# Five dense layers and a layer norm on eight cores: first loads in halves, more warm-up matmuls, and the second layer's splits spread over the first drains

## The chip, the cores and the metric

The kernel runs on the 8 cores of one Trainium2 chip, two dies of four cores. Each core takes 256 of the 2048 rows and reads all the weights; the cores do not talk to one another. The metric is the time of one execution in microseconds (us) on the device, of the slowest core.

## The reference, cut to what matters

x is 2048 x 1024; every weight is 1024 x 1024, but out_w, which is 3072 x 1024.

```python
linear_out = x @ linear_w + linear_b
deep_out = silu(x @ deep1_w + deep1_b)
deep_out = silu(deep_out @ deep2_w + deep2_b)
cross_term = x * (x @ cross_w.T) + cross_b
cross_out = cross_term @ proj_w + proj_b
combined = concatenate([linear_out, deep_out, cross_out], axis=-1)
combined = (combined - bn_mean) * rsqrt(bn_var + BN_EPS) * bn_gamma + bn_beta
out = silu(combined @ out_w + out_b)
mu, var = mean(out), mean(square(out - mu))        # over each row
out = (out - mu) * rsqrt(var + LN_EPS) * ln_gamma + ln_beta
```

## The kernel before, in words

Precision. Each fp32 operand is split into a high part, its copy rounded to fp32r (ScalarE, ACTIVATE Copy), and a low part, the rest (VectorE, a subtraction). A product is then three: high times high and high times low in one matmul 512 columns wide (`hi_step`, L279), low weight times high activation in one 256 wide (`lo_step`, L284).

Work and staging. The weights come as a stream of 64 chunks of 128 x 1024 (512 KB), in the order deep1, cross, deep2, proj, linear (8 chunks each), then out_w (24). SyncE loads them into `w_raw` (6 slots), ScalarE and VectorE split them into `w_split` (6 slots), TensorE uses them. I call chunk c "c0", "c1" and so on. A tile t is one block of 128 output features of one layer (8 per layer, 40 in all); it lies in PSUM bank t % 8. From tile 8 on, tile t needs just chunk t, and takes 16 matmuls. The first layer (tiles 0 to 7) is different: its chunks are cut so that each can be used for several tiles as soon as it lands, and all eight tiles end together at the end of that layer, in order.

The first layer's loads. The tuple `LEAD` lists the pieces of c0 to c7 in order of loading, splitting and use: c0 as 256, 256 and 512 columns, c1 in two halves, c2 to c7 whole. `X_PIECES` lists the pieces of x, by block of 128 input features: blocks 0 and 1 alone, then 2 and 3, 4 and 5, 6 and 7 in pairs. `x_with(i)` puts a piece of x just ahead of the first piece of weights that needs it. c2 and c3 together hold all that x blocks 2 and 3 are multiplied with; c4 and c5 hold the same for blocks 4 and 5. SyncE, ScalarE, VectorE and TensorE all walk through `LEAD` in its order. The queues of ScalarE and VectorE are strictly in order.

The drain. When a tile is done, ScalarE copies the low half out of PSUM (`tile_low`, L416), VectorE adds (`tile_total`, L514), which frees the bank, ScalarE applies the function (`tile_value`, L443) and copies the high part (`tile_hi`, L455), and VectorE makes the low part (`tile_lo`, L547). Iteration t of the loop on both engines is low or total of tile t, high or low part of tile t - 1, a split of a later chunk, and the value of tile t. Tile 8 takes bank 0, so TensorE waits (`wait_bank_read`) for the total of tile 0, and for c8.

In the kernel before, c8, c9, c10 and c11 are split (L395 on ScalarE, L496 on VectorE) ahead of the loop's iteration 0, iterations 0 to 6 split nothing, and iteration t from 7 on splits chunk t + 5.

Ahead of everything, TensorE runs `WARM` = 9 matmuls on a tile of ones (L297), which nobody reads; each is recorded as two instructions. The last part of the kernel (out_w, the bias, SiLU, layer norm, stores) is not touched.

Of the kernel before, what the change touches and what calls it, by code (L numbers as in the profile page):

```python
# [17 lines left out]
ROWS, D = 2048, 1024  # L18
R = ROWS // CORES
RT = R // P  # L20
K = D // P
# [4 lines left out]
OUTER = 6  # L26
# [1 line left out]
TILES = len(LAYERS) * K  # L28
CHUNKS = TILES + 3 * K
TAIL = 6  # L30
WARM = 9
RAW = 6
SPLIT = 6
AHEAD = SPLIT - 1

FIRST_IN_LOOP = SPLIT + OUTER
RING = 4
BN_EPS, LN_EPS = 1e-3, 1e-6

# [15 lines left out]
STORES = ((0, 0, 512), (0, 512, 1024), (1, 0, 256), (1, 256, 640), (1, 640, 1024))  # L55


X_PIECES = ((0, 1), (1, 2), (2, 4), (4, 6), (6, 8))

LEAD = ((0, 0, 256), (0, 256, 512), (0, 512, D), (1, 0, 512), (1, 512, D)) + tuple((c, 0, D) for c in range(2, K))


def lead_steps(piece):

    c, lo, hi = piece
    for at in range(lo, hi, P):  # L70
        if c % 2:
            yield 2 * (c // 2) + at // P % 2, WIDE + at // (2 * P)
        else:
            yield 2 * (c // 2) + at // (WIDE * P), at // P % WIDE


def split_count(c):

    return len(LEAD) - K + c + 1 if c else 3


def rec_tower(nc, x_t, stream, params, rows, out):
    ctx = ExitStack()
    with ctx:  # L84
# [3 lines left out]
        def sem(name):  # L88
            return ctx.enter_context(nc.semaphore(name))
# [37 lines left out]
        prm_loaded = sem("prm_loaded")  # L127
        x_loaded = [sem(f"x_loaded{i}") for i in range(len(X_PIECES))]
        lead_loaded = [sem(f"lead_loaded{i}") for i in range(len(LEAD))]
        w_loaded = [sem(f"w_loaded{i}") for i in range(RAW)]  # L130
# [45 lines left out]
        def wait_chunk_used(eng, c):  # L176
            if c < OUTER:
                eng.wait_ge(chunk_done, c + 1)
            elif c < K:
                eng.wait_ge(first_layer_done, WIDE if c == OUTER else K)  # L180
            else:
                eng.wait_ge(chunk_done, OUTER + c - K + 1)

        def x_piece_of(k):
            return next(i for i, (lo, hi) in enumerate(X_PIECES) if lo <= k < hi)

        def lead(tensor, i):

            c, lo, hi = LEAD[i]
            return tensor[:, c % RAW, lo:hi]  # L190

        def x_with(i):

            blocks = {k for k, _ in lead_steps(LEAD[i])} - {k for p in LEAD[:i] for k, _ in lead_steps(p)}
            return sorted({x_piece_of(k) for k in blocks})
# [45 lines left out]
        def _(sp):  # L241
            def load_x(i):
                lo, hi = X_PIECES[i]
                sp.dma_start(x_raw[:, lo:hi, :], x_t[lo:hi].rearrange("k p r -> p k r")).then_inc(x_loaded[i], 16)  # L244

            def lead_source(i):

                c, lo, hi = LEAD[i]
                if c % 2:
# [4 lines left out]
            def lead_target(i):  # L254

                return lead(w_raw, i).rearrange("p (m n) -> p m n", n=2 * P) if LEAD[i][0] % 2 else lead(w_raw, i)

# [18 lines left out]
        def _(pe):  # L276
# [18 lines left out]
            pe.wait_ge(ones_ready, 1)  # L295
            for _ in range(WARM):
                nc.tensor.matmul(bank[:, 0, 0:P], ones[:, :], ones[:, :], start=True, stop=True)  # L297
# [24 lines left out]
            for m in range(K):  # L322
                if m % WIDE == 0:
                    pe.wait_ge(w_ready, split_count(OUTER + m // WIDE))
                    pe.wait_ge(x_ready, len(X_PIECES))
                for k in range(OUTER, K):
# [52 lines left out]
        def _(act):  # L379
            def split_x_hi(i):  # L380
                lo, hi = X_PIECES[i]
                act.wait_ge(x_loaded[i], 16)
                nc.scalar.activation(x_split[:, lo:hi, 0, :], x_raw[:, lo:hi, :], ACT.Copy).then_inc(x_hi, 1)
# [5 lines left out]
            def split_hi(c):  # L389
                if c >= CHUNKS:  # L390
                    return

                act.wait_ge(w_loaded[c % RAW], 16 * ((c - K) // RAW + 1))
                wait_chunk_used(act, c - SPLIT)
                nc.scalar.activation(w_split[:, c % SPLIT, 0, :], w_raw[:, c % RAW, :], ACT.Copy).then_inc(w_hi, 1)  # L395
# [11 lines left out]
            def tile_low(t):  # L407

                layer, m = layer_of(t)
                wait_tile(act, t)  # L410
                if t >= RING:

                    wait_bank_read(act, t - RING)
                low, part = lows[:, t % RING, :], bank[:, t % BANKS, R:2 * R]
                if layer in TOTALLED:
                    done = nc.scalar.activation(low, part, ACT.Copy)  # L416
                else:
                    at = bn_column(layer, m)

                    act.wait_ge(bn_ready, 1)  # L420
                    done = nc.scalar.activation(low, part, ACT.Identity, bias=shift[:, at:at + 1],  # L421
                                                scale=scale[:, at:at + 1])
                done.then_inc(low_ready, 1)
# [28 lines left out]
            def tile_hi(t):  # L452
                layer, m = layer_of(t)
                wait_value(act, t)
                nc.scalar.activation(dest[layer][:, m, 0, :], vals[:, t % RING, :], ACT.Copy).then_inc(val_hi, 1)  # L455

            for c in range(K, FIRST_IN_LOOP):
                split_hi(c)
            for t in range(TILES):

                tile_low(t)
                if t:
                    tile_hi(t - 1)
                if t + AHEAD >= FIRST_IN_LOOP:
                    split_hi(t + AHEAD)
                tile_value(t)
            tile_hi(TILES - 1)
            for c in range(TILES + AHEAD, CHUNKS):
# [2 lines left out]
            for i, piece in enumerate(Z_PIECES):  # L471
                r, lo, hi, _ = piece
# [6 lines left out]
        def _(dve):  # L479
            def split_x_lo(i):  # L480
                lo, hi = X_PIECES[i]
                dve.wait_ge(x_hi, i + 1)
                nc.vector.tensor_tensor(x_split[:, lo:hi, 1, :], x_raw[:, lo:hi, :],
                                        x_split[:, lo:hi, 0, :].bitcast(F32), ALU.subtract).then_inc(x_ready, 1)
# [6 lines left out]
            def split_lo(c):  # L491
                if c >= CHUNKS:
                    return

                dve.wait_ge(w_hi, split_count(c))
                nc.vector.tensor_tensor(w_split[:, c % SPLIT, 1, :], w_raw[:, c % RAW, :],  # L496
                                        w_split[:, c % SPLIT, 0, :].bitcast(F32), ALU.subtract).then_inc(w_ready, 1)
# [45 lines left out]
            def tile_lo(t):  # L543
                layer, m = layer_of(t)

                dve.wait_ge(val_hi, t + 1)
                nc.vector.tensor_tensor(dest[layer][:, m, 1, :], vals[:, t % RING, :],  # L547
                                        dest[layer][:, m, 0, :].bitcast(F32), ALU.subtract).then_inc(act_ready, 1)

            for c in range(K, FIRST_IN_LOOP):  # L550
                split_lo(c)
            for t in range(TILES):
                tile_total(t)
                if t:
                    tile_lo(t - 1)
                if t + AHEAD >= FIRST_IN_LOOP:
                    split_lo(t + AHEAD)
                tile_norm(t)
            tile_lo(TILES - 1)
            for c in range(TILES + AHEAD, CHUNKS):  # L560
# [133 lines left out]
```

## Time and profile before

| what | value |
|---|---|
| three runs | 198.71, 199.12, 200.55 us; median 199.12 |
| profiled execution, its own time | 201.52 us |
| span of its slowest core, core 6 | 199.7 us |
| spans of the other seven cores | 196.8 to 197.9 us |
| TensorE busy on core 6 | 186.5 us, 93% of the span |
| VectorE, ScalarE busy on core 6 | 128.7 us, 110.8 us |
| DMA on core 6, mean | 188 GB/s |

The span goes from a core's first to its last recorded instruction; the profiled execution took 1.8 us more than its longest span. Matmuls are pipelined, so the busy time of TensorE counts a matmul from its start to its modelled end, and matmuls overlap; the start to start distance is what a matmul costs in a row of them.

### The profile page before, as it was taken

What the parts mean: (1) busy time and instruction counts of PE and PEld (TensorE: products, weight loads), DVE (VectorE), ACT (ScalarE), POOL (GpSimd) and SP (SyncE); (2) the same over time, 40 slices, a digit from 0 to 9 for tenths busy, and PEclk for the clock granted to TensorE, in tenths of its full rate; (3) what the DMA queues carried; (4) which work ended last, traced back from release to release, by engine and by line L of the source; (5) the groups of instructions that cost most, each with busy time, mean ns of one, the idle gap of its engine ahead of it and who ended that gap; (6) DMA issues with size and microseconds to landing.
All of it is one profiled execution on the core that took longest, in us unless ns stands there. A gap on an engine that the chain in (4) does not pass through costs nothing.

```text
span 199.7 us, 2753 instructions; the slowest of 8 cores (196.8 to 199.7 us)
## 1 busy us (share of the span) xinstructions
PE 186.5 (93%) x1018; PEld 161.7 (81%) x1018; DVE 128.7 (64%) x191; ACT 110.8 (55%) x183; POOL 13.6 (7%) x24
## 2 busy tenths in 40 slices
PE   7499995999999999999999999999999999999950
PEld 7488884888888888888888888888888888888840
DVE  1265668669999787789677776854433444334784
ACT  3354666899888767786766667833344334421120
POOL 2381000030000000000000000000000000000311
PEclk9789999699999999999999999999999999999995
DMA  4999998839986856458866564698666670000023
GB/s 46 323 278 298 322 304 256 290 15 257 386 285 197 249 197 203 141 186 210 218 201 201 187 183 175 202 282 240 187 164 194 199 204 10 0 3 0 0 107 105
DMA packets 13357, 37.47 MB, mean 188 GB/s; under 512 B 1296, under 2 KB 5008, under 8 KB 13344
## 3 DMA queue, kind: packets, MB, share of 16 engines
q1 hardware_dynamic: 12880, 35.66, 58.5%
q0 software_dynamic: 464, 1.64, 3.8%
q8 instruction: 8, 0.13, 0.3%
q14 instruction: 5, 0.04, 0.1%
HBM read 36.25 MB, written 1.05 MB: 187 GB/s over the span
## 4 chain that ended last, share of the span: by engine, by line
PE 75%; DMA 11%; DVE 6%; SPq 2%; ACT 2%; issue 1%; POOL 1%; POOLq 1%; DVEq 0%
PE bank L279 31%; PE bank L284 15%; DMA w_raw<-stream 11%; PE bank L353 10%; PE bank L354 10%; PE bank L356 10%; DVE w_split L496 2%; SPq L263 1%; DVE stats L573 1%; DVE bank L566 1%; SPq L244 1%; POOLq L84 1%; POOL rstd L649 1%; ACT y L475 1%; DVE y L589 1%
## 5 line engine op out<-in xcount | busy, mean ns | idle before, releaser
L496 DVE TENSOR_TENSOR w_split<-w_raw,w_split 128x1024 fp32r<-128x1024 f32 x56 | 68.4, 1224 | 37.0 <-ACT w_split L395 36.9
L395 ACT ACTIVATE w_split<-w_raw 128x1024 fp32r<-128x1024 f32 x56 | 58.9, 1053 | 30.5 <-PE bank L356 29.2
L279 PE MATMUL bank<-x_split,w_split 128*128 128x512 f32 x192 | 65.3, 411 | 4.8 <-ACT w_split L387 2.6
L279 PEld LDWEIGHTS bank<-x_split,w_split 128*128 128x128 f32 x192 | 35.9, 196 | 12.2 <-ACT w_split L387 2.9
L284 PE MATMUL bank<-x_split,w_split 128*128 128x256 f32 x192 | 45.7, 286 | 0.0
L284 PEld LDWEIGHTS bank<-x_split,w_split 128*128 128x128 f32 x192 | 35.1, 195 | 2.4 <-DVE w_split L488 0.2
L279 PE MATMUL bank<-cross_split,w_split 128*128 128x512 f32 x64 | 22.0, 396 | 0.0
L279 PE MATMUL bank<-h_split,w_split 128*128 128x512 f32 x64 | 22.0, 396 | 0.0
L488 DVE TENSOR_TENSOR w_split<-w_raw,w_split 128x1024 fp32r<-128x1024 f32 (+2 forms) x11 | 10.3, 935 | 11.0 <-ACT w_split L387 10.9
L284 PE MATMUL bank<-h_split,w_split 128*128 128x256 f32 x64 | 16.5, 279 | 0.0
L284 PE MATMUL bank<-cross_split,w_split 128*128 128x256 f32 x64 | 16.5, 279 | 0.0
L421 ACT ACTIVATE lows<-bank,shift,scale 128x256 f32<-128x256 f32 x16 | 9.0, 561 | 12.7 <-PE bank L279 12.7
L387 ACT ACTIVATE w_split<-w_raw 128x1024 fp32r<-128x1024 f32 (+2 forms) x11 | 9.1, 826 | 10.7 <-DMA w_raw<-stream 10.5
L353 PE MATMUL bank<-w_split,h_split 128*128 128x512 f32 (+1 forms) x40 | 13.8, 347 | 0.0
L354 PE MATMUL bank<-w_split,h_split 128*128 128x512 f32 (+1 forms) x40 | 13.7, 347 | 0.0
L353 PE MATMUL bank<-w_split,proj_norm 128*128 128x512 f32 (+1 forms) x40 | 13.6, 349 | 0.0
L353 PE MATMUL bank<-w_split,deep_norm 128*128 128x512 f32 (+1 forms) x40 | 13.6, 349 | 0.0
L279 PEld LDWEIGHTS bank<-cross_split,w_split 128*128 128x128 f32 x64 | 11.5, 188 | 2.2
L279 PEld LDWEIGHTS bank<-h_split,w_split 128*128 128x128 f32 x64 | 11.5, 188 | 2.2
L354 PE MATMUL bank<-w_split,proj_norm 128*128 128x512 f32 (+1 forms) x40 | 13.2, 349 | 0.0
L354 PE MATMUL bank<-w_split,deep_norm 128*128 128x512 f32 (+1 forms) x40 | 13.2, 349 | 0.0
L356 PE MATMUL bank<-w_split,h_split 128*128 128x512 f32 (+1 forms) x40 | 12.9, 347 | 0.0
(64 smaller groups left out, 232.7 us busy)
## 6 DMA issues: line engine op xcount, KB each, us to landing
w_raw<-stream SPq DMA_DIRECT2D x62, 512.0 KB, 4.9
w_raw<-stream SPq DMA_DIRECT2D x3, 256.0 KB, 6.9
x_raw<-x_t SPq DMA_DIRECT2D x3, 256.0 KB, 10.8
out_bias<-rows POOLq DMA_DIRECT2D x1, 512.0 KB, 6.0
ln_gamma<-rows POOLq DMA_DIRECT2D x1, 512.0 KB, 7.7
ln_beta<-rows POOLq DMA_DIRECT2D x1, 512.0 KB, 10.2
out<-y SPq DMA_DIRECT2D x2, 256.0 KB, 2.1
out<-y SPq DMA_DIRECT2D x2, 192.0 KB, 1.9
```

Of the source, the lines that this page charges most:

```text
L84: with ctx:
L244: sp.dma_start(x_raw[:, lo:hi, :], x_t[lo:hi].rearrange("k p r -> p k r")).then_inc(x_loaded[i], 16)
L279: return nc.tensor.matmul(bank[:, b, :], w, act[:, k, :, :].rearrange("p h r -> p (h r)"), start=k == 0, stop=k == K - 1)
L284: return nc.tensor.matmul(bank[:, b, 0:R], w, act[:, k, 0, :], start=False, stop=False)
L353: nc.tensor.matmul(z_out(p), hi, w_hi_part[:, p[1]:p[2]], start=q == 0, stop=False)
L354: nc.tensor.matmul(z_out(p), hi, w_lo_part[:, p[1]:p[2]], start=False, stop=False)
L356: last = nc.tensor.matmul(z_out(p), lo, w_hi_part[:, p[1]:p[2]], start=False, stop=q == 3 * K - 1)
L387: nc.scalar.activation(lead(w_split[:, :, 0, :], i), lead(w_raw, i), ACT.Copy).then_inc(w_hi, 1)
L395: nc.scalar.activation(w_split[:, c % SPLIT, 0, :], w_raw[:, c % RAW, :], ACT.Copy).then_inc(w_hi, 1)
L421: done = nc.scalar.activation(low, part, ACT.Identity, bias=shift[:, at:at + 1], scale=scale[:, at:at + 1])
L488: nc.vector.tensor_tensor(lead(w_split[:, :, 1, :], i), lead(w_raw, i), lead(w_split[:, :, 0, :], i).bitcast(F32), ALU.subtract).then_inc( ...
L496: nc.vector.tensor_tensor(w_split[:, c % SPLIT, 1, :], w_raw[:, c % RAW, :], w_split[:, c % SPLIT, 0, :].bitcast(F32), ALU.subtract).then_ ...
```

## The change

Three edits. (1) c1, c2 and c3 come in halves of 512 columns (c1 did before), and x blocks 2 and 3 come one by one, on SyncE, ScalarE, VectorE and TensorE alike. (2) 14 warm-up matmuls in place of 9. (3) Only c8 is split ahead of iteration 0; c9, c10 and c11 are split in iterations 0, 1 and 2, iterations 3 to 6 split nothing, and from iteration 7 on all is as before.

```diff
-WARM = 9
+WARM = 14
...
-FIRST_IN_LOOP = SPLIT + OUTER
...
-X_PIECES = ((0, 1), (1, 2), (2, 4), (4, 6), (6, 8))
+X_PIECES = ((0, 1), (1, 2), (2, 3), (3, 4), (4, 6), (6, 8))
...
-LEAD = ((0, 0, 256), (0, 256, 512), (0, 512, D), (1, 0, 512), (1, 512, D)) + tuple((c, 0, D) for c in range(2, K))
+HALVED = 4
+LEAD = (((0, 0, 256), (0, 256, 512), (0, 512, D))
+        + tuple((c, lo, lo + 512) for c in range(1, HALVED) for lo in (0, 512))
+        + tuple((c, 0, D) for c in range(HALVED, K)))
...
-    return len(LEAD) - K + c + 1 if c else 3
+    return sum(piece[0] <= c for piece in LEAD) + max(c + 1 - K, 0)
...
+        def split_with(t):
+            if t < SPLIT + OUTER - K - 1:
+                return K + 1 + t
+            return t + AHEAD if t + AHEAD >= SPLIT + OUTER else None
...
-            for c in range(K, FIRST_IN_LOOP):
-                split_hi(c)
+            split_hi(K)
             for t in range(TILES):
                 tile_low(t)
                 if t:
                     tile_hi(t - 1)
-                if t + AHEAD >= FIRST_IN_LOOP:
-                    split_hi(t + AHEAD)
+                if split_with(t) is not None:
+                    split_hi(split_with(t))
                 tile_value(t)
```

VectorE's loop is changed in the same way, with `split_lo`. SPLIT is 6, OUTER 6, K 8 and AHEAD 5, so `split_with` gives 9, 10, 11 for t = 0, 1, 2, nothing for 3 to 6, and t + 5 from 7 on.

ScalarE from the last pieces of the first layer to the first drains, before (L395 splits c8 to c11, L416 is the low half of a tile, L443 the value, L455 the high part):

```order
L387 ACTIVATE w_split<-w_raw 128x1024 x2
L395 ACTIVATE w_split<-w_raw 128x1024 x4
L416 ACTIVATE lows<-bank 128x256
L443 ACTIVATE vals<-totals,prm 128x256
L416 ACTIVATE lows<-bank 128x256
L455 ACTIVATE h_split<-vals 128x256
L443 ACTIVATE vals<-totals,prm 128x256
```

and the same place after (the lines are eight further on, so L403 is the split, L424 the low half, L451 the value, L463 the high part):

```order
L395 ACTIVATE w_split<-w_raw 128x1024 x2
L403 ACTIVATE w_split<-w_raw 128x1024
L424 ACTIVATE lows<-bank 128x256
L403 ACTIVATE w_split<-w_raw 128x1024
L451 ACTIVATE vals<-totals,prm 128x256
L424 ACTIVATE lows<-bank 128x256
L463 ACTIVATE h_split<-vals 128x256
L403 ACTIVATE w_split<-w_raw 128x1024
L451 ACTIVATE vals<-totals,prm 128x256
L424 ACTIVATE lows<-bank 128x256
L463 ACTIVATE h_split<-vals 128x256
L403 ACTIVATE w_split<-w_raw 128x1024
```

Tile 0's low half now stands behind one split, not four, and each of the next three splits stands ahead of a value.

VectorE at the same place, before (L496 splits c8 to c11, L514 is the total that frees a bank):

```order
L488 TENSOR_TENSOR w_split<-w_raw,w_split 128x1024 x2
L496 TENSOR_TENSOR w_split<-w_raw,w_split 128x1024 x4
L514 TENSOR_TENSOR totals<-bank,lows 128x256 x2
L547 TENSOR_TENSOR h_split<-vals,h_split 128x256
L514 TENSOR_TENSOR totals<-bank,lows 128x256
```

and after (L503 is the split, L521 the total, L554 the low part):

```order
L495 TENSOR_TENSOR w_split<-w_raw,w_split 128x1024 x2
L503 TENSOR_TENSOR w_split<-w_raw,w_split 128x1024
L521 TENSOR_TENSOR totals<-bank,lows 128x256
L503 TENSOR_TENSOR w_split<-w_raw,w_split 128x1024
L521 TENSOR_TENSOR totals<-bank,lows 128x256
L554 TENSOR_TENSOR h_split<-vals,h_split 128x256
L503 TENSOR_TENSOR w_split<-w_raw,w_split 128x1024
L521 TENSOR_TENSOR totals<-bank,lows 128x256
L554 TENSOR_TENSOR h_split<-vals,h_split 128x256
L503 TENSOR_TENSOR w_split<-w_raw,w_split 128x1024
```

The total of tile 0 now stands behind the split of c8 alone.

ScalarE at the start, before (L383 is x, L387 a piece of weights):

```order
L387 ACTIVATE w_split<-w_raw 128x512 x3
L383 ACTIVATE x_split<-x_raw 128x2x256
L387 ACTIVATE w_split<-w_raw 128x1024 x2
L383 ACTIVATE x_split<-x_raw 128x2x256
L387 ACTIVATE w_split<-w_raw 128x1024 x2
```

and after (L391 is x, L395 a piece of weights):

```order
L395 ACTIVATE w_split<-w_raw 128x512 x3
L391 ACTIVATE x_split<-x_raw 128x256
L395 ACTIVATE w_split<-w_raw 128x512
L391 ACTIVATE x_split<-x_raw 128x256
L395 ACTIVATE w_split<-w_raw 128x512 x3
L391 ACTIVATE x_split<-x_raw 128x2x256
L395 ACTIVATE w_split<-w_raw 128x1024 x2
```

The pair of x blocks and c2 and c3 have become six steps; from x blocks 4 and 5 on, the order is the same.

## Rows read from the trace of the kernel before

**Rows 1.** The view of all cores: span, and mean granted TensorE clock.

```profile
core 0: 197.9 us, clock 0.987
...
core 5: 197.8 us, clock 0.978
core 6: 199.7 us, clock 0.973
```

**Rows 2.** Timeline of TensorE on core 6, end of the first layer and tile 8.

```profile
31.74 0.40 PE L279 MATMUL bank<-x_split,w_split 128*128 128x512 f32 x1
34.32 0.47 PE L279 MATMUL bank<-x_split,w_split 128*128 128x512 f32 x1 [2.18 <-DVE totals L514]
...
36.41 0.63 PE L279 MATMUL bank<-x_split,w_split 128*128 128x512 f32 x1
```

**Rows 3.** Timeline of ScalarE and VectorE on core 6, same place: start, us, engine, line.

```profile
27.31 1.06 ACT L395 ACTIVATE w_split<-w_raw 128x1024 fp32r<-128x1024 f32 x1 [0.25 <-DMA w_raw<-stream]
...
28.41 1.23 DVE L496 TENSOR_TENSOR w_split<-w_raw,w_split 128x1024 fp32r<-128x1024 f32 x1
...
29.06 1.06 ACT L395 ACTIVATE w_split<-w_raw 128x1024 fp32r<-128x1024 f32 x1 [0.69 <-DMA w_raw<-stream]
...
30.16 3.68 DVE L496 TENSOR_TENSOR w_split<-w_raw,w_split 128x1024 fp32r<-128x1024 f32 x3 [0.52 <-ACT w_split L395]
...
33.75 0.42 DVE L514 TENSOR_TENSOR totals<-bank,lows 128x256 f32<-128x256 f32 x1
```

**Rows 4.** The same view and core: drains without a split, then with one.

```profile
38.43 0.36 ACT L416 ACTIVATE lows<-bank 128x256 f32<-128x256 f32 x1
...
39.70 0.36 ACT L416 ACTIVATE lows<-bank 128x256 f32<-128x256 f32 x1
...
43.89 1.23 DVE L496 TENSOR_TENSOR w_split<-w_raw,w_split 128x1024 fp32r<-128x1024 f32 x1 [0.50 <-ACT w_split L395]
...
46.16 1.22 DVE L496 TENSOR_TENSOR w_split<-w_raw,w_split 128x1024 fp32r<-128x1024 f32 x1
```

**Rows 5.** Timeline of TensorE, core 0: the idle times of the first layer, tile 8.

```profile
4.92 0.78 PE L279 MATMUL bank<-x_split,w_split 128*128 128x512 f32 x2
...
8.94 1.19 PE L279 MATMUL bank<-x_split,w_split 128*128 128x512 f32 x4 [1.41 <-ACT w_split L387]
...
15.19 2.11 PE L279 MATMUL bank<-x_split,w_split 128*128 128x512 f32 x8 [1.64 <-ACT w_split L387]
...
33.92 0.47 PE L279 MATMUL bank<-x_split,w_split 128*128 128x512 f32 x1 [1.64 <-DVE totals L514]
```

**Rows 6.** The same view of core 5: c2, c3, and tiles 8 and 9.

```profile
15.20 3.68 PE L279 MATMUL bank<-x_split,w_split 128*128 128x512 f32 x8 [2.38 <-ACT w_split L387]
...
33.47 0.63 PE L279 MATMUL bank<-x_split,w_split 128*128 128x512 f32 x2
...
36.24 0.62 PE L279 MATMUL bank<-x_split,w_split 128*128 128x512 f32 x2
```

**Rows 7.** The same view of core 6: warm-up, first piece, c4.

```profile
1.06 3.93 PE L297 MATMUL bank<-ones 128*128 128x128 f32 x18 [1.06 <-DVE ones L499]
...
7.57 0.89 PE L279 MATMUL bank<-x_split,w_split 128*128 128x512 f32 x2 [2.58 <-ACT w_split L387]
...
20.63 2.11 PE L279 MATMUL bank<-x_split,w_split 128*128 128x512 f32 x8
```

**Rows 8.** Timeline of ScalarE, core 0: x blocks 2 and 3, c2, then c4.

```profile
12.37 0.63 ACT L383 ACTIVATE x_split<-x_raw 128x512 fp32r<-128x512 f32 x1 [0.63 <-DMA x_raw<-x_t]
14.08 1.06 ACT L387 ACTIVATE w_split<-w_raw 128x1024 fp32r<-128x1024 f32 x1 [1.08 <-DMA w_raw<-stream]
...
18.90 1.06 ACT L387 ACTIVATE w_split<-w_raw 128x1024 fp32r<-128x1024 f32 x1 [0.91 <-DMA w_raw<-stream]
```

**Rows 9.** The same view of core 5: c4.

```profile
19.90 1.06 ACT L387 ACTIVATE w_split<-w_raw 128x1024 fp32r<-128x1024 f32 x1 [1.72 <-DMA w_raw<-stream]
```

**Rows 10.** DMA issues of core 6 in its first 16 us: transfers, KB each, us to landing.

```profile
w_raw<-stream SPq DMA_DIRECT2D x7, 512.0 KB, 12.3
```

More of the change, by code:

```diff
@@ L548, in tile_lo @@
                                         dest[layer][:, m, 0, :].bitcast(F32), ALU.subtract).then_inc(act_ready, 1)
-            for c in range(K, FIRST_IN_LOOP):
-                split_lo(c)
+            split_lo(K)
             for t in range(TILES):
@@ L555, in _ @@
                     tile_lo(t - 1)
-                if t + AHEAD >= FIRST_IN_LOOP:
-                    split_lo(t + AHEAD)
+                if split_with(t) is not None:
+                    split_lo(split_with(t))
                 tile_norm(t)
```

## The prediction, made before the result

> **What bounds the kernel now.** I began with the view of all cores, because the metric is the slowest one. Core 6 has 199.7 us and the other seven 196.8 to 197.9 [rows 1]; core 6 must have lost some 2 us that the others did not, and its clock is also the lowest, 0.973.
>
> Next I followed TensorE on core 6. It is busy for 93% of the span, so only the times when it is idle, or slow, can be taken away. After the first layer's last matmul, at 31.74 + 0.40 = 32.14 us, it stands still for 2.18 us until the total of tile 0 [rows 2]. Core 0 has the same stop, of 1.64 us [rows 5], and so have cores 1 to 4 and 7. Core 5 alone has none: it gets to tile 8 only at 33.47 [rows 6]. From tile 8 to the end no core's TensorE waits again until the last stage. So the span is the start of tile 8 plus a constant: 197.9 - 33.92 = 164.0 on core 0 [rows 1, 5], 197.8 - 33.47 = 164.3 on core 5 [rows 1, 6], 199.7 - 34.32 = 165.4 on core 6 [rows 1, 2]. The 1.4 us that core 6 has over core 0 are its clock: after its stop a matmul of 512 columns takes 0.63 in place of 0.40 us [rows 2], 1.2 GHz in place of 2.4. Core 0, whose stop was shorter, went on at 2.4 GHz [rows 5].
>
> Who causes the stop? VectorE and ScalarE [rows 3]. The eight tiles end one after the other, each with four matmuls that take a quarter of a tile's 2.8 us, so tile 0's sums had been ready since 32.14 - 7 x 0.7 = 27.2 us. But VectorE worked on c8 at 28.41 and then on c9, c10 and c11 in a block of 3.68 us from 30.16, and only at 33.75 did the total that frees bank 0 start. Nobody needs c11 before tile 11, some 8 us later.
>
> The other idle times lie in the first layer: 1.41 and 1.64 us on core 0 [rows 5], 2.38 on core 5 ahead of c2, and after that stop its eight matmuls took 3.68 us [rows 6], where eight of the same kind take 2.11 [rows 7], the half clock again. All wait for ScalarE's high part, and ScalarE waits for the load [rows 8, 9].
>
> **The change, part by part.** *The drains.* On core 6 c8's low part ends at 28.41 + 1.23 = 29.64 [rows 3], and tile 0's low half fits on ScalarE between c8 (ends 28.37) and c9's landing at 29.06 [rows 3]. The total can run at about 29.7 to 30.1, two us before the first layer ends at 32.14. The stop of 2.18 us goes, and with it the reason for the half clock.
>
> What is late next? First, the chunks. VectorE has c9 ready at 30.16 + 1.23 = 31.4, as before. c10 now stands behind the value of tile 0 (0.51), low of tile 1 (0.36) and high of tile 0 (0.4) on ScalarE: high part 31.3 to 32.3, low part to 33.6. Then each iteration with a split takes what 43.89 to 46.16 shows, 2.27 us [rows 4], so c11 is ready at 35.8. A tile takes 36.24 - 33.47 = 2.77 us, 2.8 rounded [rows 6]. TensorE wants c9 at 32.1 + 2.8 = 34.9, c10 at 37.7, c11 at 40.5: margins of 3.5, 4.1 and 4.7 us, no wait. Second, c12, the split of iteration 7. Tile 2's value ends the last iteration with a split at about 34.5; five more iterations at 39.70 - 38.43 = 1.27 us [rows 4] bring ScalarE to the low half of tile 7 at about 40.5, the high part of c12 ends at about 42.1 and the low part at 43.3. TensorE wants it at 32.1 + 4 x 2.8 = 43.3. That is a margin of zero, between -0.5 and +0.5 by the roundings; before, it was ready at 43.89 + 1.23 = 45.1. Later chunks come every 2.27 us and are used every 2.8, so a wait there happens once and is worth 0 to 0.5 us. I take 0.1. Third, banks: totals of tiles 1 to 7 come at 1.3 to 2.3 us each, banks are wanted every 2.8.
>
> SyncE's loads of c15, c16 and c17 wait for c9, c10 and c11, and are issued 0, 1 and 2 us later than before; these chunks are used 17 us or more after that.
>
> *The halves.* Core 0's stop ahead of c2 (1.64 us) is covered from half of it on. ScalarE took x blocks 2 and 3 at 12.37 and c2 at 14.08 [rows 8]. With halves, the first half of c2 lands about half of those 1.71 us sooner, 0.86, and its copy is 1.06 - 0.63 = 0.43 us shorter [rows 8]: TensorE gets to c2 about 1.3 us sooner. Cost: three more copies on ScalarE. Two of 0.63 us for one of 1.06 is 0.2 us each, on an engine that waits 0.63 to 1.08 us for each load [rows 8], so nothing on the path.
>
> But the gain has a floor, c4, whose load is not halved and whose bytes have the same bytes ahead of them. ScalarE takes c4 at 18.90 on core 0, 19.90 on core 5 [rows 8, 9]. On core 6 TensorE waited for c4 (20.63) and ended the layer at 32.14, 11.5 us later [rows 2, 7]. So the first layer cannot end before c4's copy + 1.06 + 11.5: 31.5 us on core 0, 32.5 on core 5, 32.1 on core 6. Against the start of tile 8 before that is 2.4, 1.0 and 2.2 us.
>
> *Three more transfers, and narrower ones.* The first seven transfers of 512 KB needed 12.3 us from issue to landing [rows 10], so the queue is long and SyncE's three extra issues hide behind it. Whether the engines lose rate by it, no row shows directly. Bounds: 0 (c4 lands at the same time), and at the other end the pace of the smaller transfers. On core 0 TensorE starts on the last 256 KB of c0 at 8.94 and on c2 at 15.19 [rows 5]; two halves of c1, two x blocks and c2 lie between, five times 256 KB in 6.25 us, 1.25 each, against half of 1.71, 0.86, for c2 behind x [rows 8]. That is 0.4 us for each of the three, 1.2 in all, as an estimate. I take 0, the queue being full either way, and keep 1.2 for a rival.
>
> *Warm-ups.* The 18 instructions take 3.93 us, 0.22 each [rows 7]. Ten more are 2.2 us at that pace, or 1.1 if the array is at its full clock by then; the rows don't tell which. On core 0 the first real matmul, at 4.92 right behind the warm-ups [rows 5], moves to 6.0 or 7.1. The stops of 1.41 and 1.64 us that follow [rows 5] take that in, so nothing on the path. On core 6 the idle 2.58 us at 7.57 [rows 7] shrink by as much and the slow matmuls behind it may go; but c4 was what this core waited for, so nothing either.
>
> On the clock I go by these rows: stops of 2.18, 2.38 and 2.58 us were followed by matmuls at half speed [rows 2, 6, 7], those of 1.41 and 1.64 were not [rows 5].
>
> **The sum.** Spans after, for this execution: core 0 31.5 + 164.0 = 195.5, core 6 32.1 + 164.0 = 196.1, core 5 32.5 + 164.3 = 196.8, plus 0.1 for c12. The slowest is 196.9, with the 1.8 outside the span 198.7, against 201.52. But this execution is dearer than the median: 199.12 - 1.8 gives a slowest span of 197.3, one without core 6's accident. Such a core gains between 1.0 (as core 5, late by its loads) and 2.4 (as core 0). I take the middle, 1.7: **197.4 us**.
>
> **The rivals.** *A, the slowest core is always one with late loads.* Core 5 speaks for it: it did not stop at tile 8 at all, so nothing that concerns the drains can help it. Gain 0.6 to 1.0, time 198.3. Against it: core 0 was longer than core 5 and is of the other kind.
>
> *B, everything pays.* Executions with a clock loss are as frequent as one core in eight in this profile, so the slowest core of eight often is one; if the loss of 1.4 us goes from the median execution too, the gain is 2.4 + some of it: 196.2. Against it: the median run's 197.3 has no room for such a core.
>
> *C, slower.* The halves make TensorE quicker ahead of c4, so its idle time collects there. On core 5 the first half of c2 would be ready at 15.20 - 1.3 = 13.9, c2 and c3 would take 5.6 us and end at 19.5, and c4 is ready at 19.90 + 1.06 = 20.96 [rows 6, 9], a stop of 1.5 us, where there was hardly one. If c4 also lands 1.2 us later, by the upper bound above, the stop is 2.7 us, longer than all those that cost the clock. The half clock costs 3.68 - 2.11 = 1.6 us once [rows 6, 7]. The sum on such a core is 1.2 + 1.6 - 1.0 = 1.8 us slower than before: 200.9. It decides from a stop of about 2 us ahead of c4. Against it: the bytes ahead of c4 are the same. The Trainium skill (DMA: Bandwidth & Descriptors, section Bandwidth) has the rule behind this rival: put much into one transfer, since small ones fall short of the rate. By that rule the halves are a loss, where the sum counts them at nothing; no row here compares the two rates alone.
>
> *D, the wait moves to c12.* Margin zero, computed above. If ScalarE or VectorE is later by 1 us, TensorE stops 1 us at tile 12: 198.3. Against it: the same loop is measured, and c12's margin before was 0.5 us or so as well.
>
> **How the numbers follow.** Forecast 197.4 with 0.55 (196.7 to 198.2), A 0.15, B 0.14, D 0.06, C 0.06, and 0.04 for something that I don't see. For 8 in 10 the range takes in the forecast, B, A and D: 196.1 to 199.0. A measurement of this kernel can tell about 1% from no change, 2.0 us. Under 197.13 lie B and nearly half of the forecast's own range: 0.42. Within 1%: the rest of it, A, D: 0.52. Slower by over 1%, most of C and of what I don't see: 0.06.
>
> **What would show it.** Right: TensorE goes from the first layer to tile 8 without a stop on most cores, the total of tile 0 is done before that, the first layer ends 11.5 us after c4's high part, and the spans less the start of tile 8 stay at 164. Wrong: c4 lands over 0.5 us later than before; a stop ahead of c4 with 0.63 us matmuls behind it; a stop at tile 12; warm-ups that end after 7 us with c0 long split. The forecast is wrong as a whole if the median executions were not bound by the stop at tile 8.

## The result, and the profile after

| | before | changed |
|---|---|---|
| median of 8 runs | 199.54 us | 197.69 us |
| profiled execution | 201.52 us | 197.6 us |
| slowest span | 199.7 us (core 6) | 195.8 us (core 2) |
| TensorE busy on that core | 93% | 95% |

The ratio is 0.9888, 95% interval 0.9862 to 0.9915: 1.1% or 2.2 us faster. Two more comparisons, on another chip, gave 0.9913 and 0.9916, 1.7 us faster. I had forecast 197.4 against a median of 199.12, 1.7 us less. One of the eight runs of the changed kernel took 220.22 us, with die 0 at a lower clock; here and below such runs are in the medians and not in the ratios.

The view of all cores, to be read beside [rows 1]. No core is far from the rest now, and none has a low clock:

```profile
core 0: 195.2 us, clock 0.993
core 1: 194.9 us, clock 0.993
core 2: 195.8 us, clock 0.986
...
core 5: 195.1 us, clock 0.986
core 6: 195.0 us, clock 0.990
```

TensorE on core 0 of the changed kernel, around the end of the first layer. It answers to [rows 2, 5]:

```profile
30.52 0.40 PE L287 MATMUL bank<-x_split,w_split 128*128 128x512 f32 x1
30.76 0.28 PE L292 MATMUL bank<-x_split,w_split 128*128 128x256 f32 x1
30.87 0.63 PE L287 MATMUL bank<-x_split,w_split 128*128 128x512 f32 x2
31.34 0.39 PE L292 MATMUL bank<-x_split,w_split 128*128 128x256 f32 x2
```

The row at 30.87 joins two matmuls of 512 columns, the last of tile 7 and the first of tile 8, which starts at 31.1: there is no stop between them. Before, core 0 ended the layer at 32.3 and started tile 8 at 33.92. The rest of the span is what it was: 195.2 - 31.1 = 164.1 us, 164.0 before.

ScalarE and VectorE on the same core, answering to [rows 3]:

```profile
25.77 1.06 ACT L403 ACTIVATE w_split<-w_raw 128x1024 fp32r<-128x1024 f32 x1
26.74 0.36 ACT L424 ACTIVATE lows<-bank 128x256 f32<-128x256 f32 x1
26.86 1.23 DVE L503 TENSOR_TENSOR w_split<-w_raw,w_split 128x1024 fp32r<-128x1024 f32 x1
27.05 1.06 ACT L403 ACTIVATE w_split<-w_raw 128x1024 fp32r<-128x1024 f32 x1
28.01 0.42 DVE L521 TENSOR_TENSOR totals<-bank,lows 128x256 f32<-128x256 f32 x1
28.34 1.22 DVE L503 TENSOR_TENSOR w_split<-w_raw,w_split 128x1024 fp32r<-128x1024 f32 x1
```

c8, the low half of tile 0, c9, and at 28.01 the total, 3 us before TensorE wants the bank. The clock's record for this execution shows the full 2.4 GHz on all eight cores from 7 us on until the last stage.

The floor that I had named shows too. ScalarE on core 0, c4's copy, and then TensorE on c4:

```profile
18.65 1.06 ACT L395 ACTIVATE w_split<-w_raw 128x1024 fp32r<-128x1024 f32 x1 [1.74 <-DMA w_raw<-stream]
```

```profile
19.76 2.11 PE L287 MATMUL bank<-x_split,w_split 128*128 128x512 f32 x8 [0.81 <-ACT w_split L395]
```

c4's high part is ready at 18.65 + 1.06 = 19.71, TensorE has waited 0.81 us for it, and tile 8 starts 11.4 us later. By the same reading, with the start of tile 8 taken for the end of the first layer, that distance is 11.4 us on cores 0, 1, 3, 5 and 6, 11.6 to 12.0 on the other three. Before, TensorE stood still ahead of tile 8 on most cores, so there I take the modelled end of the last matmul, which lies 0.16 us behind the start of tile 8 where nothing waits: 11.6 us on cores 1 and 6, the same floor, and 12.3 to 12.9 on the other six. c4 did not land later for all the narrower transfers: its copy starts at 18.3 us in the mean of the cores, 18.7 before. Between executions that mean differs by up to 0.9 us; over the nine profiles of this document with c2 and c3 in halves and c4 whole it is 18.0, and over the four with all three whole it is 18.0 too.

### The profile page after: what moved, and what is told of

The parts are those of the page before. It is cut to its first block, busy times and chain, and to the rows that moved or that the text cites. A ratio compares the mean times of both kernels' runs of the same rounds, so it can differ in the third digit from the quotient of the medians.

```text
span 195.8 us, 2784 instructions; the slowest of 8 cores (194.4 to 195.8 us)
## 1 busy us (share of the span) xinstructions
PE 186.0 (95%) x1028; PEld 161.0 (82%) x1028; DVE 128.4 (66%) x194; ACT 110.6 (57%) x186; POOL 13.1 (7%) x24
## 3 DMA queue, kind: packets, MB, share of 16 engines
q0 software_dynamic: 464, 1.64, 3.1%
## 4 chain that ended last, share of the span: by engine, by line
PE 77%; DMA 10%; DVE 4%; SPq 2%; ACT 2%; issue 1%; POOL 1%; POOLq 1%; DVEq 0%; ACTq 0%
PE bank L287 32%; PE bank L292 16%; DMA w_raw<-stream 10%; PE bank L361 10%; PE bank L362 10%; PE bank L364 10%; DVE stats L579 1%; SPq L271 1%; DVE bank L572 1%; ACT w_split L395 1%; SPq L252 1%; DVE w_split L495 1%; POOLq L85 1%; POOL rstd L655 1%; ACT y L482 1%
## 5 line engine op out<-in xcount | busy, mean ns | idle before, releaser
L503 DVE TENSOR_TENSOR w_split<-w_raw,w_split 128x1024 fp32r<-128x1024 f32 x56 | 68.5, 1224 | 35.8 <-ACT w_split L403 35.8
L403 ACT ACTIVATE w_split<-w_raw 128x1024 fp32r<-128x1024 f32 x56 | 58.8, 1053 | 29.3 <-PE bank L364 29.2
L287 PE MATMUL bank<-x_split,w_split 128*128 128x512 f32 x192 | 63.1, 398 | 1.0 <-ACT w_split L395 1.0
L292 PE MATMUL bank<-x_split,w_split 128*128 128x256 f32 x192 | 45.0, 280 | 0.3 <-DVE w_split L495 0.3
L287 PEld LDWEIGHTS bank<-x_split,w_split 128*128 128x128 f32 x192 | 34.2, 188 | 8.2 <-ACT w_split L395 1.8
L292 PEld LDWEIGHTS bank<-x_split,w_split 128*128 128x128 f32 x192 | 34.2, 189 | 3.1 <-DVE w_split L495 0.9
L495 DVE TENSOR_TENSOR w_split<-w_raw,w_split 128x512 fp32r<-128x512 f32 (+2 forms) x13 | 10.6, 816 | 10.6 <-ACT w_split L395 10.5
L395 ACT ACTIVATE w_split<-w_raw 128x512 fp32r<-128x512 f32 (+2 forms) x13 | 9.5, 731 | 10.4 <-DMA w_raw<-stream 10.1
L361 PE MATMUL bank<-w_split,proj_norm 128*128 128x512 f32 (+1 forms) x40 | 13.6, 349 | 0.0
L361 PE MATMUL bank<-w_split,deep_norm 128*128 128x512 f32 (+1 forms) x40 | 13.6, 349 | 0.0
L287 PEld LDWEIGHTS bank<-cross_split,w_split 128*128 128x128 f32 x64 | 11.5, 188 | 2.2
L287 PEld LDWEIGHTS bank<-h_split,w_split 128*128 128x128 f32 x64 | 11.5, 188 | 2.2
L364 PE MATMUL bank<-w_split,h_split 128*128 128x512 f32 (+1 forms) x40 | 12.9, 347 | 0.0
```

The costliest lines, as they stand in the source:

```text
L287: return nc.tensor.matmul(bank[:, b, :], w, act[:, k, :, :].rearrange("p h r -> p (h r)"), start=k == 0, stop=k == K - 1)
L292: return nc.tensor.matmul(bank[:, b, 0:R], w, act[:, k, 0, :], start=False, stop=False)
L361: nc.tensor.matmul(z_out(p), hi, w_hi_part[:, p[1]:p[2]], start=q == 0, stop=False)
L364: last = nc.tensor.matmul(z_out(p), lo, w_hi_part[:, p[1]:p[2]], start=False, stop=q == 3 * K - 1)
L395: nc.scalar.activation(lead(w_split[:, :, 0, :], i), lead(w_raw, i), ACT.Copy).then_inc(w_hi, 1)
L495: nc.vector.tensor_tensor(lead(w_split[:, :, 1, :], i), lead(w_raw, i), lead(w_split[:, :, 0, :], i).bitcast(F32), ALU.subtract).then_inc( ...
```

## The experiments

All medians are in us; "ratio" is that to the kernel before on the same chip, with its 95% interval. Lines are those of the changed kernel but where a diff shows the kernel before.

**The drains alone.** The changed kernel with the first pieces as before and 9 warm-ups, which is the kernel before with the third edit.

```diff
-WARM = 14
+WARM = 9
-X_PIECES = ((0, 1), (1, 2), (2, 3), (3, 4), (4, 6), (6, 8))
+X_PIECES = ((0, 1), (1, 2), (2, 4), (4, 6), (6, 8))
-HALVED = 4
+HALVED = 2
```

> The kernel before with the third edit alone: c8 split ahead of the first drain, c9 to c11 in iterations 0 to 2; no further halves, 9 warm-ups. Theory (the stop at tile 8 was the cost, the loads of the first layer are the next floor): no stop at tile 8, the first layer ends where it did before, 31.0 to 33.5 us, and tile 8 starts there; 1.0 to 1.6 us faster than before, near 198.2. Rival 1 (the start is the cost, the drains only shift the wait): a stop of 1 us or more shows up at c9 to c12, time within 0.5 us of before. Rival 2 (it is all the drains): the whole gain of 1.9 to 2.2 us.

Measured: 198.03 against 199.44, ratio 0.9941 (0.9916 to 0.9966), the lower end of what the theory gave. No core stops at tile 8, and none at c9 to c12. Tile 8 starts at 30.0 to 31.8 us, a little earlier than the 31.0 to 33.5 I had expected. What is left is the start. Core 2:

```profile
1.06 4.12 PE L305 MATMUL bank<-ones 128*128 128x128 f32 x18 [1.06 <-DVE ones L506]
7.09 0.74 PE L287 MATMUL bank<-x_split,w_split 128*128 128x512 f32 x2 [1.91 <-ACT w_split L395]
...
9.80 1.91 PE L287 MATMUL bank<-x_split,w_split 128*128 128x512 f32 x4
```

The first pair behind the stop of 1.91 us still takes 0.74 us, but the four matmuls at 9.80 take 1.91 us, at 1.2 GHz. On core 1 the first layer ends 13.6 us after c4's high part, and tile 8 starts as late as 31.6. So the drains are worth 0.6%, about 1.2 us. Rival 1 fails on both counts. The whole gain of rival 2 isn't there either: the interval, 0.7 to 1.7 us, ends below its 1.9.

**The halves alone.** The changed kernel with 9 warm-ups and c8 to c11 split ahead, as before.

```diff
-WARM = 14
+WARM = 9
...
-            split_hi(K)
+            for c in range(K, SPLIT + OUTER):
+                split_hi(c)
...
-            if t < SPLIT + OUTER - K - 1:
-                return K + 1 + t
```

> The kernel before with c2, c3 and x blocks 2 and 3 in halves alone; 9 warm-ups, c8 to c11 split ahead of the first drain. Theory: the first layer ends up to 1 us earlier, but tile 8 still waits for the total behind four splits, whose time is set by the landing of c10 and c11; the stop only grows, by as much, and longer stops lose the clock on more cores: between 0 and 1 us slower than before, taken as 0.3. Rival 1 (the start is the cost): 0.5 to 1.5 us faster by itself.

Measured: 200.15 against 199.44, ratio 1.0063 (1.0030 to 1.0096), slower, as the theory had it. Core 2, which now ends the layer at 30.9:

```profile
30.49 0.39 PE L285 MATMUL bank<-x_split,w_split 128*128 128x512 f32 x1
32.77 0.47 PE L285 MATMUL bank<-x_split,w_split 128*128 128x512 f32 x1 [1.89 <-DVE totals L520]
```

On this core the stop takes in all that the halves give. Over all compared runs of this kernel 3.6 of its eight cores had a mean clock under 0.983, against 2.3 for the kernel before and 0.0 for the changed one.

**The warm-ups alone.** The kernel before with `WARM = 14`.

```diff
-WARM = 9
+WARM = 14
```

> The kernel before with 14 warm-ups alone. Theory: nothing, within 0.3 us of before; the matmuls of the first pieces run at 0.40 in place of 0.63 us on the cores that stood still for 2 us ahead of c0, and the idle time moves to the later stops. Rival 1 (the start is the cost): 0.5 us or more faster, since the clock is kept.

Measured: 199.94 against 199.44, ratio 1.0018 (0.9989 to 1.0047): nothing, as the theory had it. No core of this profile runs its first pieces at half clock. Core 3, the slowest with 198.6 us, loses its clock at tile 8 instead:

```profile
33.23 0.47 PE L279 MATMUL bank<-x_split,w_split 128*128 128x512 f32 x1 [2.10 <-DVE totals L514]
...
34.37 0.63 PE L279 MATMUL bank<-x_split,w_split 128*128 128x512 f32 x1
```

**The changed kernel with 9 warm-ups.**

```diff
-WARM = 14
+WARM = 9
```

> The changed kernel with 9 warm-ups in place of 14. Theory: within 0.3 us of the changed kernel, near 197.8, since the first layer ends 11.3 us after the copy of c4 either way; some cores show half-speed matmuls at 7 to 12 us. Rival 1: 0.5 us or more slower than the changed kernel, with a first layer that ends later than c4 allows on the cores that lost the clock.

Measured: 198.4 against 199.44, ratio 0.9955 (0.9930 to 0.9981). The changed kernel had 0.9888 on another chip, so the theory's "within 0.3 us" looked wrong and rival 1 right. The profile is on its side: cores 1, 3 and 5 run matmuls of c0 or c1 at half clock, reach tile 8 only 12.5 to 13.0 us after c4's high part, and core 5 is the slowest of the eight. The edit was run again beside the changed kernel, below. Against the drains alone on the same chip (0.9941), this kernel differs by the halves, and has gained nothing from them.

**The changed kernel again, and without the further halves.** The second keeps 14 warm-ups and the drains:

```diff
-X_PIECES = ((0, 1), (1, 2), (2, 3), (3, 4), (4, 6), (6, 8))
+X_PIECES = ((0, 1), (1, 2), (2, 4), (4, 6), (6, 8))
-HALVED = 4
+HALVED = 2
```

> The changed kernel once more, for comparison within one chip. Ratio to before 0.989 plus or minus 0.003; the first layer ends 11.4 us after c4's high part on most cores.

> The changed kernel without the further halves: 14 warm-ups and the drains. Theory now (the drains take the stop away, the warm-ups take away the slow clock at 7 to 12 us, the halves shorten the wait ahead of c2): no half-speed matmuls before c2, but a stop of 0.5 to 1.5 us ahead of c2 on cores that are early there; the first layer ends 11.4 to 12.9 us after c4's high part; ratio 0.991 to 0.994, 0.5 to 1 us slower than the changed kernel. Rival (the halves are worth nothing, the warm-ups alone made the difference between the drains alone and the full change): the same time as the changed kernel within 0.3 us.

Measured: changed kernel 197.58, ratio 0.9913 (0.9878 to 0.9948), with the 11.4 us behind c4's high part on four of eight cores; without the halves 197.88, ratio 0.9911 (0.9878 to 0.9944). The rival holds: no difference that can be measured (0.0 us, uncertain by some 0.7), against 0.5 to 1 us expected. The stop ahead of c2 that the halves were to shorten is there, 1.45 us on core 4:

```profile
14.12 2.12 PE L287 MATMUL bank<-x_split,w_split 128*128 128x512 f32 x8 [1.45 <-ACT w_split L395]
```

and on core 6, which waits 1.49 us there, the first layer ends 12.4 us after c4's high part, at 31.6. In the changed kernel on the same chip nobody waits for c2, but the latest core starts tile 8 at 31.7 all the same, after a stop of 0.94 us ahead of c4:

```profile
20.37 2.11 PE L287 MATMUL bank<-x_split,w_split 128*128 128x512 f32 x8 [0.94 <-ACT w_split L395]
```

Over all compared runs the mean of the cores' spans is 194.8 us with the halves and 195.0 without, and the mean of the slowest core's span 195.9 and 196.0. So the halves take the wait ahead of c2 away, and what is left of it in the time is 0.1 to 0.2 us, less than the runs can tell. Why so little is left stays open. That the slowest core is one with a late c4 fits the changed kernel here (core 0 has the latest c4), but not the kernel without the halves: there cores 5 and 6 come last, and it is core 3 whose c4 is latest.

**c4 and c5 in halves too.**

```diff
-X_PIECES = ((0, 1), (1, 2), (2, 3), (3, 4), (4, 6), (6, 8))
+X_PIECES = ((0, 1), (1, 2), (2, 3), (3, 4), (4, 5), (5, 6), (6, 8))
-HALVED = 4
+HALVED = 6
```

> The changed kernel with c4 and c5 and x blocks 4 and 5 in halves too. Theory (c4's landing is the floor of the first layer): TensorE starts on c4 0.8 to 1.2 us earlier after its load, the first layer ends 0.5 to 1 us earlier on cores that waited for c4, and the time falls by 0.3 to 0.8 us against the changed kernel. Rival (c4 is no floor, or c5 to c7 or c12 take its place at once, or more transfers land later): within 0.2 us or slower.

Measured: 197.79, ratio 0.9911 (0.9881 to 0.9940), the same as the changed kernel. The floor only moves: core 0 runs through c4 and c5 without a stop and then waits for the low part of c6,

```profile
25.81 0.39 PE L292 MATMUL bank<-x_split,w_split 128*128 128x256 f32 x1 [1.30 <-DVE w_split L495]
```

and its tile 8 starts at 31.6. Cores 3 and 4 have the same stop, of 0.97 and 0.78 us. The other five have no stop after 10 us: from there to tile 8 they are held by matmuls alone. So c4 is one floor of several. Another is the work itself: in the changed kernel's second profile cores 3 and 4 run from their first matmul at 6.64 and 6.38 to tile 8 at 29.70 and 29.63 without a stop, 23.06 and 23.25 us.

**Too many warm-ups.**

```diff
-WARM = 14
+WARM = 24
```

> The changed kernel with 24 warm-ups. Theory: ten more are 20 instructions at 0.107 us each, so the warm-ups end near 9 us and the first piece starts there; 11.2 us of c0 to c3 then end at 20.3 us, 0.8 us after c4 is ready at 19.5, so the first layer ends about 0.8 us later on every core and the time rises by 0.5 to 1 us. Rival (there is slack left ahead of c4): within 0.3 us.

Measured: 197.91, ratio 0.9916 (0.9886 to 0.9945): against 197.58 and 0.9913 no loss that can be measured, so the rival holds for the time, and my 0.5 to 1 us was too much. On core 0 the warm-ups end at 8.9, and no stop follows up to tile 8 at 31.86, 23.25 us after the first matmul:

```profile
1.06 7.80 PE L305 MATMUL bank<-ones 128*128 128x128 f32 x48 [1.06 <-DVE ones L506]
8.61 0.71 PE L287 MATMUL bank<-x_split,w_split 128*128 128x512 f32 x2
```

The mean of all cores' spans is 0.7 us longer (195.5 against 194.8), as expected; the mean of the slowest core's is 196.0 against 195.9. In this profile the early cores pay and the slowest, which still waits for c4 (0.77 us on core 5), does not.

**c12 earlier.** c12 goes to iteration 3, and all later chunks come one iteration sooner.

```diff
-AHEAD = SPLIT - 1
+AHEAD = SPLIT
...
-            if t < SPLIT + OUTER - K - 1:
+            if t < SPLIT + OUTER - K:
                 return K + 1 + t
-            return t + AHEAD if t + AHEAD >= SPLIT + OUTER else None
+            return t + AHEAD if t + AHEAD > SPLIT + OUTER else None
```

> The changed kernel with one more split moved forward: c12 in iteration 3 in place of 7, and all later ones an iteration earlier. Theory (c12 is the next thing late, on cores whose first layer ends early): the 0.2 to 0.3 us inside tile 12 on cores 2 and 4 go, the span less the start of tile 8 is 164.0 plus or minus 0.3 on all cores; 0 to 0.3 us faster than the changed kernel. Rival (the wait is noise of the slowest core): no difference that can be measured.

The wait that it is about, in the changed kernel, core 2: the last matmul of 512 columns of tile 11 and the first of tile 12 take 0.86 us from 42.67, where such a pair takes 0.63 at tile 8, because VectorE makes c12's low part from 41.76. From the start of tile 11 to that of tile 13 it is 0.27 us on core 2 and 0.34 us on core 4 more than on the others; the two later profiles of the changed kernel have no such wait on any core.

```profile
42.67 0.86 PE L287 MATMUL bank<-x_split,w_split 128*128 128x512 f32 x2
```

```profile
41.76 1.23 DVE L503 TENSOR_TENSOR w_split<-w_raw,w_split 128x1024 fp32r<-128x1024 f32 x1 [0.50 <-ACT w_split L403]
```

Measured: 197.79, ratio 0.9914 (0.9885 to 0.9944). The wait is gone: on core 5, whose tile 12 begins earliest, at 40.9, c12's low part is made by 34.2,

```profile
32.94 1.22 DVE L503 TENSOR_TENSOR w_split<-w_raw,w_split 128x1024 fp32r<-128x1024 f32 x1
```

and the span less the start of tile 8 is 163.8 to 164.3 us on all cores. But the changed kernel beside it had 197.75 and 0.9916: what 0.3 us on some cores is worth cannot be measured.

**Three splits ahead.** c8, c9 and c10 ahead of the first drain, c11 in iteration 0.

```diff
-            split_hi(K)
+            for c in range(K, K + 3):
+                split_hi(c)
...
-            if t < SPLIT + OUTER - K - 1:
-                return K + 1 + t
+            if t == 0:
+                return K + 3
```

> The changed kernel with c8, c9 and c10 split ahead of the first drain, c11 in iteration 0. Theory (the stop is the sum of the splits that stand ahead of tile 0's total): the total comes some 2.5 us later than in the changed kernel, near 31.0 to 32.0 us, against a first layer that ends at 30.5 to 31.5: a stop of 0.5 to 1.2 us; time 0.5 to 1.0 us slower than the changed kernel, so about half of the gain is lost. Rival (only the landing of the chunks sets it): no stop, same time as the changed kernel.

Measured: 198.09, ratio 0.9941 (0.9910 to 0.9971), some 0.3 to 0.5 us slower than the changed kernel beside it (197.75, 0.9916), a difference that the runs do not tell from none. The stop is back on five of eight cores, 0.16 to 0.59 us, at the lower end of the 0.5 to 1.2 expected or below it. VectorE and TensorE on core 0:

```profile
30.50 0.42 DVE L522 TENSOR_TENSOR totals<-bank,lows 128x256 f32<-128x256 f32 x1
```

```profile
31.06 0.47 PE L287 MATMUL bank<-x_split,w_split 128*128 128x512 f32 x1 [0.59 <-DVE totals L522]
```

The total comes at 30.50, 2.5 us later than at one split ahead on core 0 of the first profile, as computed. So the profile confirms the place, and "no stop" of the rival fails; the first layer ended late enough to hide most of the delay, and the loss of time that the theory gave is not shown.

**Nine warm-ups and the changed kernel, side by side.** The edit is that of the fourth experiment.

> The changed kernel with 9 warm-ups again, now beside the changed kernel on one chip. Theory from the runs so far (warm-ups fill the idle time ahead of c0 and keep the clock): 0.5 to 0.9 us slower than the changed kernel, with two or three cores whose matmuls run at 0.63 us between 7 and 12 us and whose first layer ends 12.5 us or more after c4's high part. Rival (the difference seen was one between chips): within 0.2 us.

> The changed kernel a third time, as the measure for the other three on this chip: ratio to before 0.990 plus or minus 0.003.

Measured: 9 warm-ups 198.26, ratio 0.9946 (0.9921 to 0.9970); 14 warm-ups 197.75, ratio 0.9916 (0.9886 to 0.9946). Core 2 with 9:

```profile
7.26 0.73 PE L287 MATMUL bank<-x_split,w_split 128*128 128x512 f32 x2 [2.01 <-ACT w_split L395]
...
9.55 2.07 PE L287 MATMUL bank<-x_split,w_split 128*128 128x512 f32 x4
```

and core 5 with 14, whose c0 was as late:

```profile
1.06 5.51 PE L305 MATMUL bank<-ones 128*128 128x128 f32 x28 [1.06 <-DVE ones L506]
7.01 0.74 PE L287 MATMUL bank<-x_split,w_split 128*128 128x512 f32 x2 [0.44 <-ACT w_split L395]
...
9.90 1.20 PE L287 MATMUL bank<-x_split,w_split 128*128 128x512 f32 x4 [0.32 <-ACT w_split L395]
```

With 9, cores 1, 2, 5 and 6 run at half clock there and reach tile 8 12.2 to 12.7 us after c4's high part, much as expected. A stop of 2.01 us becomes one of 0.44, and four matmuls 1.20 us in place of 2.07. The intervals of this pair overlap, but the times of the two kernels, taken on one chip, differ in the mean by 0.6 us with an uncertainty of 0.5, my estimate from the single runs. And 9 warm-ups against 14 were 0.9955 and 0.9946 against 0.9888, 0.9913 and 0.9916, and without the halves 0.9941 against 0.9911, all one way: 0.3 to 0.7%, about 0.7 us, though two of these three pairs compare different chips.

The profiles say it more clearly. In the five with 9 warm-ups, 18 of 40 cores run matmuls of c0 or c1 behind the first pair at half clock; in the nine with 14 or 24, none of 72. It is not only a matter of keeping the clock. On 8 of the 18 it had never risen: the warm-up instructions start 0.21 us apart to the last, where they come 0.11 us apart at full clock, and the clock's record begins only after 10 us. Core 7 of the drains alone is one; compare the first pair behind its stop, 1.22 us, with the 0.74 of core 2 above:

```profile
1.06 4.21 PE L305 MATMUL bank<-ones 128*128 128x128 f32 x18 [1.06 <-DVE ones L506]
7.21 1.22 PE L287 MATMUL bank<-x_split,w_split 128*128 128x512 f32 x2 [1.95 <-ACT w_split L395]
```

None of the other kernels beats the changed one by more than can be measured.

## Why the prediction was right, and where a step was wrong

*The stop at tile 8.* Right in place and cause. It was the total of tile 0 behind four splits; with one ahead it is gone, with three it is back in part. The drains alone give 1.2 us; the prediction had no figure for them by themselves, but the stops that they take away, 1.64 us on core 0 and 2.18 on core 6, are the larger part of what it counted.

*What is late next.* c9 to c11 did not stop TensorE, and c12 had its margin of zero: some 0.3 us late on cores 2 and 4 of one profile, inside the 0 to 0.5 I had given, and in time on every core of the changed kernel's two later profiles.

*164 us from tile 8 on.* It was 163.8 to 164.8 us on every core of the fourteen profiles but the three that lost the clock at tile 8, with 165.4 to 165.5, so the start of tile 8 can be read as a time. On core 5 of the kernel before I had read it 0.2 us early, from a row that joins two matmuls [rows 6].

*The halves, the step that failed.* I had them bring the slowest cores to c4's floor. On core 0 they stand for 0.8 of the 2.4 us (the layer ended at 32.3 and was to end at 31.5; the rest is the stop), on core 5 for all of the 1.0. They take the wait ahead of c2 away on the cores that have it, and the time hardly moves. Measured with the other two edits in place they give 0.0 us (ratio 0.9911 without them, 0.9913 with them), uncertain by some 0.7; with 9 warm-ups they give nothing either (0.9941 without them, 0.9955 with them).

*The warm-ups, the other one.* I had counted them at nothing on all cores, since c4 would bound the layer whatever came before. On core 6, where I looked, that was so [rows 7]. On cores 3 and 4 of the same profile the first layer ended 12.6 to 12.8 us after c4's high part, not 11.5, and they had run c0 at half clock up to 12 us. With the drains in place such a core is the slowest one in two of the three profiles with 9 warm-ups; warm-ups are worth about 0.7 us there, and nothing without the drains, since the stop at tile 8 swallows it. One of my own signs of being wrong showed as well: on cores 4 and 7 of the changed kernel the warm-ups ended after 7 us with two pieces of c0 already copied. On core 4 no stop follows from the first matmul at 6.98 to tile 8 at 30.40, so there the warm-ups and not c4 set the start of tile 8; it cost no time that shows, as with 24 warm-ups.

So that the number came out so near, 1.7 us against 1.7 to 2.2, is in part luck: the stop was rightly placed, and of the rest 0.8 to 1.0 for the halves stood where 0.7 for the warm-ups belonged. *Rival C* was wrong in its premise: c4 landed no later, and stops ahead of it were at most 1.06 us in the first profile, with no loss of clock. By the batching rule of the Trainium skill (DMA: Bandwidth & Descriptors, section Bandwidth) the halves should have cost rate; the traces show no cost beyond their scatter, with c4's copy at 18.0 us with and without halves, at transfers of 256 KB in a long queue.

*Rival B* was right that cores with a lost clock are common. Over all compared runs of the experiments, 2.1 to 2.5 cores of eight in each run of the kernel before had a mean clock under 0.983; in the changed kernel 0.0 to 0.14. That count is rough, and it is not the loss of 1.4 us at tile 8 that the rival priced: cores 4 and 5 of the profile before are in it by a loss ahead of c4, with spans of 197.2 and 197.8 us, and core 3, at half clock until 13 us, is not, with 0.991. How many cores lose the clock at tile 8 in the other runs is not shown.

## What to carry to other kernels

Where an in-order engine both prepares operands and frees accumulators, count what is queued ahead of the first release: work that is only wanted three tiles later costs its full length there. Value an edit by what it does on the slowest core once the other edits are in: two of these three were worth nothing or less alone, and one became worth about 0.7 us after the wait behind it had gone. And check a floor on every core, not on the one where it was found.

## What the runs showed of the hardware that I had not expected

How long TensorE stood still does not tell by itself whether it loses its clock, as I had assumed from three stops. Ahead of c0, stops of 1.59 and 1.91 us were followed by the fall to 1.2 GHz in the profile of the drains alone, and one of 2.17 us on its core 5 was not. At tile 8, 2.10 and 2.18 us were, 1.81 and 1.89 were not, and two cores of the same execution, of the halves alone, did it the wrong way round. Core 0:

```profile
32.06 0.47 PE L285 MATMUL bank<-x_split,w_split 128*128 128x512 f32 x1 [1.80 <-DVE totals L520]
...
33.40 0.63 PE L285 MATMUL bank<-x_split,w_split 128*128 128x512 f32 x1
```

Core 6, which had no slow matmul behind its stop:

```profile
32.89 0.47 PE L285 MATMUL bank<-x_split,w_split 128*128 128x512 f32 x1 [2.21 <-DVE totals L520]
```

So a stop of 1.6 to 2.2 us is a risk and not a threshold.

The granted clock of a stretch can be silent on a slow clock. Core 3 of the kernel before, TensorE, then the view of windows (us of PE, PEld, DVE, ACT and POOL busy, PEclk, DMA share, GB/s):

```profile
9.97 1.91 PE L279 MATMUL bank<-x_split,w_split 128*128 128x512 f32 x4
```

```profile
5.00:10.00 5.00, 3.27 (x11) 2.45 (x10) 1.51 (x4) 1.96 (x5) 2.14 (x2) 1.00 0.98 303
10.00:15.00 5.00, 5.00 (x21) 4.24 (x21) 2.96 (x5) 2.70 (x4) 4.45 (x8) 1.00 0.96 285
```

Four matmuls in 1.91 us are at half speed, by the rows above, where PEclk says 1.00. The clock's record of this core begins only at 13.06 us, and the view counts time without a record as full speed, so its 1.00 says nothing on the time before. Core 4 ran at half speed at the same time, and there the record covers it:

```profile
8.70:12.00 3.30, 3.30 (x10) 2.72 (x11) 2.66 (x5) 2.50 (x5) 3.30 (x1) 0.50 1.02 322
```

So early in a kernel the length of a matmul of known shape is the surer sign, and a mean clock of 0.991, as core 3 has, does not show that a core ran at full speed.
